# A vision transformer block: patch weights centred beforehand, epsilon additions on GpSimd, maxima written by ScalarE and GpSimd

## The diff under test

- The weights of the embedding are centred once, before the first image: from each row, `mult / TERMS` times the column sums (already made by TensorE) is taken off. The passes that took the mean off each image's sums (`hm`) go away, and `embedded` reads PSUM directly. The keys' transposes then wait for `ho` (the output hx) in the place of `hm`.
- The constants of the mean and the variance are put into the multipliers (column C_SQUARE), so that two scaled reads become one copy.
- The two epsilon additions of the layer norms go from VectorE to GpSimd, ahead of the power that GpSimd took already.
- The maxima are written by ScalarE (high half) and GpSimd (low half), not negated; the keys' rows are -1 in place of 1.
- TensorE's order: embed(2) ahead of maxima(9), embed(3) and squares ahead of maxima(10), maxima(11) behind context_turned. VectorE's order: the moments and the variance among the routing pieces, ahead of largest(10).

```diff
-            pool.memset(qks[:, :, :, HEADS:, 3, 0:2].rearrange("p a t h r -> p (a t) h r"), 1.0).then_inc(S["one"], 1)
+            pool.memset(qks[:, :, :, HEADS:, 3, 0:2].rearrange("p a t h r -> p (a t) h r"), -1.0).then_inc(S["one"], 1)
...
                 def rstd_2():
                     if on_d:
+                        pool.wait_ge(S["ln2_mv"], 2 * (d + 1))
+                        carried(pool)
+                        pool.tensor_scalar(mve[:, 1, :], mv[:, 1, :, 1], EPS, None, ALU.add).then_inc(S["ln2_var"], 1)
                         pool.wait_ge(S["ln2_var"], d + 1)
...
                 def rstd_1():
                     if on_a:
+                        pool.wait_ge(S["ln1_mv"], 2 * (a + 1))
+                        carried(pool)
+                        pool.tensor_scalar(mve[:, 0, :], mv[:, 0, :, 1], EPS, None, ALU.add).then_inc(S["ln1_var"], 1)
...
+                def maxima_low():
+                    if on_m:
+                        pool.wait_ge(S["m_hi"], m + 1)
+                        pool.tensor_tensor(qks[:, p, :, 0:HEADS, 3, 1], mx[:, :, :], qks[:, p, :, 0:HEADS, 3, 0], ALU.subtract).then_inc(S["m_lo"], 1)
...
                 rstd_0()
+                maxima_low()
                 noted()
...
+                def maxima_high():
+                    if on_m:
+                        act.wait_ge(S["s_max"], 12 * (m + 1))
+                        act.wait_ge(S["q_ps"], 2 * (m + 1))
+                        act.activation(qks[:, p, :, 0:HEADS, 3, 0], mx[:, :, :], ACT.Copy).then_inc(S["m_hi"], 1)
...
                 turned(on_c, "t2", c, 0, half7, "wo_ps", c)
+                maxima_high()
...
-                            wait(pe, S["hm"], 2 * (s + 1))
+                            wait(pe, S["ho"], 2 * (s + 1))
...
-                            pe.wait_ge(S["hm"], 2 * upto(s + 1))
+                            pe.wait_ge(S["ho"], 2 * upto(s + 1))
...
                 logits()
+                embed(2)
                 maxima(9)
-                embed(2)
-                maxima(10)
-                maxima(11)
-                context_turned()
                 embed(3)
                 squares()
+                maxima(10)
+                context_turned()
+                maxima(11)
                 prefix()
                 context_out()
...
+            dve.wait_ge(S["gs"], 1)
+            dve.scalar_tensor_tensor(out=wf[:, :, 0:D], in0=ps[0:KP, 7, 0:D].unsqueeze(1).broadcast_to([KP, KT, D]), scalar=cst[0:KP, C_CENTRE:C_CENTRE + 1],
+                                     in1=wf[:, :, 0:D], op0=ALU.mult, op1=ALU.add).then_inc(S["centred"], 1)
...
-                        dve.tensor_scalar(one[:, 0, :], acc[:, :, D], -1.0 / (TERMS * SCALE), None, ALU.mult).then_inc(S["stat"], 1)
-                        dve.tensor_scalar(one[:, 1, :], acc[:, :, D + 1], SCALE ** 2 / TERMS, None, ALU.mult).then_inc(S["stat"], 1)
+                        dve.tensor_copy(one[:, 0:2, :], acc[:, :, D:D + 2].rearrange("p t c -> p c t")).then_inc(S["stat"], 1)
...
-                def centred():
-                    if embeds(s):
-                        for t in range(2):
-                            dve.scalar_tensor_tensor(out=hm[:, t, :], in0=gsum[:, :], scalar=one[:, 0, t:t + 1], in1=acc[:, t, 0:D],
-                                                     op0=ALU.mult, op1=ALU.add).then_inc(S["hm"], 1)
...
-                            dve.scalar_tensor_tensor(out=hx[0:n, 1 - p, t, :], in0=hm[0:n, t, :], scalar=one[0:n, 3, t:t + 1], in1=brow[0:n, :],
+                            dve.scalar_tensor_tensor(out=hx[0:n, 1 - p, t, :], in0=acc[0:n, t, 0:D], scalar=one[0:n, 3, t:t + 1], in1=brow[0:n, :],
...
-                def minus_maxima():
-
-                    if on_m:
-                        dve.wait_ge(S["s_max"], 12 * (m + 1))
-                        dve.wait_ge(S["q_ps"], 2 * (m + 1))
-                        dve.tensor_scalar(qks[:, p, :, 0:HEADS, 3, 0], mx[:, :, :], -1.0, None, ALU.mult).then_inc(S["m_hi"], 1)
-                        dve.wait_ge(S["m_hi"], m + 1)
-                        dve.scalar_tensor_tensor(out=qks[:, p, :, 0:HEADS, 3, 1], in0=mx[:, :, :], scalar=-1.0, in1=qks[:, p, :, 0:HEADS, 3, 0],
-                                                 op0=ALU.mult, op1=ALU.subtract).then_inc(S["m_lo"], 1)
...
                 mean1()
                 keys(1)
-                variance1()
                 rotate(0)
...
                 mean2()
-                variance2()
                 largest(1)
...
                 route(4)
+                moments()
+                route(5)
+                mean_squared()
+                route(6)
+                variance0()
                 largest(10)
-                route(5)
-                route(6)
+                route(7)
                 largest(11)
-                route(7)
-                minus_maxima()
-                moments()
                 route(8)
-                mean_squared()
-                variance0()
-                centred()
                 route(9)
                 route(10)
                 route(11)
                 embedded()
...
     c[:KP, C_MULT] = mult
+    c[:KP, C_SQUARE] = mult * (SCALE ** 2 / TERMS)
+    c[:KP, C_CENTRE] = mult / -TERMS
```

More of the change, by code:

```diff
@@ L41 @@
 STEPS = 30
-C_ID, C_TRI, C_COS, C_SIN, C_MULT, C_TOKN, C_VALID, C_FAR, C_SLOT, C_IOTA = 0, 128, 256, 1024, 1792, 1793, 1795, 1797, 1799, 1807
-N_CONST = 1816
+C_ID, C_TRI, C_COS, C_SIN, C_MULT, C_TOKN, C_VALID, C_FAR, C_SLOT, C_IOTA, C_SQUARE, C_CENTRE = 0, 128, 256, 1024, 1792, 1793, 1795, 1797, 1799, 1807, 1815, 1816
+N_CONST = 1817
 K_BLOCK, K_BEFORE, K_UPTO, K_IOTA, K_IOTA256, K_SEL, K_TAIL = 0, 128, 256, 384, 512, 640, 648
@@ L111, in build @@
         xs = sb("xs", [KP, 2, KT, GT], F16)
-        gsum = sb("gsum", [P, D])
         brow = sb("brow", [P, D])
@@ L115, in build @@
         xst = sb("xst", [P, 2, 4, 2])
-        hm = sb("hm", [P, 2, D])
         mhalf = sb("mhalf", [P, 2])
@@ L554, in _ @@
             pe.wait_ge(S["ones"], 4)
-            pe.wait_ge(S["rows"], 2)
+            pe.wait_ge(S["rows"], 1)
             def turn(name, half):
@@ L600, in squares @@
                         for t in range(2):
-                            pe.matmul(ps[:, 6, t * 256 + D + 1:t * 256 + D + 2], xss[:, t * P:(t + 1) * P], cst[0:KP, C_MULT:C_MULT + 1],
+                            pe.matmul(ps[:, 6, t * 256 + D + 1:t * 256 + D + 2], xss[:, t * P:(t + 1) * P], cst[0:KP, C_SQUARE:C_SQUARE + 1],
                                       start=True, stop=True).then_inc(S["acc"], 1)
@@ L815, in _ @@
             dve.wait_ge(S["wf"], KT)
+            dve.wait_ge(S["gs"], 1)
+            dve.scalar_tensor_tensor(out=wf[:, :, 0:D], in0=ps[0:KP, 7, 0:D].unsqueeze(1).broadcast_to([KP, KT, D]), scalar=cst[0:KP, C_CENTRE:C_CENTRE + 1],
+                                     in1=wf[:, :, 0:D], op0=ALU.mult, op1=ALU.add).then_inc(S["centred"], 1)
             dve.wait_ge(S["ones"], 2)
+            dve.wait_ge(S["centred"], 1)
             dve.tensor_scalar(wfs[:, 0, :, :], wf[:, :, :], SCALE, None, ALU.mult).then_inc(S["ones"], 1)
@@ L823, in _ @@
             dve.tensor_tensor(brow[:, :], ps[:, 6, 0:D], brow0[:, :], ALU.add).then_inc(S["rows"], 1)
-            dve.wait_ge(S["gs"], 1)
-            dve.tensor_scalar(gsum[:, :], ps[:, 7, 0:D], SCALE, None, ALU.mult).then_inc(S["rows"], 1)
-            dve.wait_ge(S["rows"], 2)
+            dve.wait_ge(S["rows"], 1)
             dve.tensor_copy(idh[:, :], ident).then_inc(S["wst"], 1)
@@ L857, in mean @@
                         dve.bn_aggr(mv[:, self.i, t, :], mvs[:, self.i, t, :]).then_inc(S[self.name + "_mv"], 1)
-                def variance(self):
-                    dve.wait_ge(S[self.name + "_mv"], 2 * self.n)
-                    dve.tensor_scalar(mve[:, self.i, :], mv[:, self.i, :, 1], EPS, None, ALU.add).then_inc(S[self.name + "_var"], 1)
             def step(s, p, half):
@@ L881, in moments @@
                         dve.wait_ge(S["acc"], 2 * (n0 + 1))
-                        dve.tensor_scalar(one[:, 0, :], acc[:, :, D], -1.0 / (TERMS * SCALE), None, ALU.mult).then_inc(S["stat"], 1)
-                        dve.tensor_scalar(one[:, 1, :], acc[:, :, D + 1], SCALE ** 2 / TERMS, None, ALU.mult).then_inc(S["stat"], 1)
+                        dve.tensor_copy(one[:, 0:2, :], acc[:, :, D:D + 2].rearrange("p t c -> p c t")).then_inc(S["stat"], 1)
                 def mean_squared():
                     if embeds(s):
-                        dve.wait_ge(S["stat"], 3 * n0 + 2)
-                        dve.scalar_tensor_tensor(out=one[:, 2, :], in0=one[:, 0, :], scalar=SCALE ** 2, in1=one[:, 0, :],
+                        dve.wait_ge(S["stat"], 2 * n0 + 1)
+                        dve.scalar_tensor_tensor(out=one[:, 2, :], in0=one[:, 0, :], scalar=1.0 / TERMS ** 2, in1=one[:, 0, :],
                                                  op0=ALU.mult, op1=ALU.mult).then_inc(S["stat"], 1)
@@ L892, in variance0 @@
                     if embeds(s):
```

(18 more changed lines are left out.)

## What the kernel has to compute

```python
# embedding
mu = jnp.mean(t, axis=-1, keepdims=True); var = jnp.var(t, axis=-1, keepdims=True)
tn = (t - mu) * jax.lax.rsqrt(var + EPS) * ln_gamma + ln_beta
h = jnp.einsum('bnp,pd->bnd', tn, W) + b
# attention on layernorm(h), with rotary positions on q and k
scores = jnp.einsum('bhqd,bhkd->bhqk', q, k) / np.sqrt(hd)
probs = softmax(scores); ctx = jnp.einsum('bhqk,bhkd->bhqd', probs, v)
h = h + (ctx @ W_out + b_out)
# experts on layernorm(h): routes = argmax, capacity 1.25 * N / E
probs = softmax(xf @ switch_w + switch_b)
out = where(keep, gelu(x @ w1[e] + b1[e]) @ w2[e] + b2[e], x) * max(probs)
```

## The kernel as it stood

| | |
|---|---|
| median of 3 executions | 2194.7 us (2192.97 to 2196.26) |
| span of the profiled execution | 2191.4 us |
| PE, TensorE matmul busy | 1777.3 us (81%) |
| DVE, VectorE busy | 1854.0 us (85%) |
| ACT, ScalarE busy | 1422.9 us (65%) |
| POOL, GpSimd busy | 1435.0 us (65%) |

### One profiled run, no edit

How to read it: one execution, slowest core, us unless ns; L and a number is a source line. 1 busy time by engine, 2 the same in 40 slices (tenths; PEclk the granted TensorE clock), 3 DMA queues, 4 the chain that set the end, 5 groups by cost and what they waited for, 6 DMA issues and landing times.

```text
span 2191.4 us, 69430 instructions
## 1 busy us (share of the span) xinstructions
PE 1777.3 (81%) x20250; PEld 1403.6 (64%) x20251; DVE 1854.0 (85%) x5077; ACT 1422.9 (65%) x2852; POOL 1435.0 (65%) x2247
## 2 busy tenths in 40 slices
PE   2588888888888888888888888888851159999998
PEld 2466666666666666666666666666631149999997
DVE  4599999999999999999999999999844956666664
ACT  0267777777777777777777777777632337777775
POOL 4457666666667666666666666666535737777775
PEclk9699999999999999999999999999965579999999
DMA  5121221221221221121122122121004412111110
GB/s 130 34 57 46 59 54 44 53 58 44 51 60 44 49 62 44 46 63 46 44 61 50 44 58 53 44 53 44 22 17 122 130 38 60 53 55 52 53 54 26
DMA packets 129572, 119.43 MB, mean 54 GB/s; under 512 B 11137, under 2 KB 123109, under 8 KB 129387
## 3 DMA queue, kind: packets, MB, share of 16 engines
q1 hardware_dynamic: 117124, 97.40, 19.1%
q0 software_dynamic: 12384, 21.21, 2.9%
HBM read 87.45 MB, written 35.59 MB: 56 GB/s over the span
## 4 chain that ended last, share of the span: by engine, by line
DVE 44%; PE 24%; issue 23%; DVEq 3%; DMA 2%; POOL 2%; ACT 1%; SPq 0%; POOLq 0%; ACTq 0%
DVE mx L929 10%; PE ps L1382 9%; PE ps L1398 8%; DVE xs L877 2%; DVE mvs L851 2%; DVE ra L934 2%; DVE qt L917 2%; DVE qk L945 2%; DVE rb L935 2%; PE ps L569 2%; DVE q2t L917 1%; DVE mve L861 1%; DVE qks L1070 1%; DVE hx L909 1%; PE ps L620 1%
## 5 line engine op out<-in xcount | busy, mean ns | idle before, releaser
L461 ACT ACTIVATE pt<-ps 128x394 f32<-128x394 f32 x768 | 354.1, 498 | 164.1 <-PE ps L620 152.3
L929 DVE TENSOR_REDUCE mx<-ps 128x2 f32<-128x394 f32 x768 | 411.7, 556 | 2.5 <-PE ps L699 2.1
L593 PE MATMUL ps<-wfs,xs 121*128 121x193 f16 x3072 | 305.2, 250 | 19.9 <-DVE xs L877 11.0
L620 PE MATMUL ps<-q2t,kms 128*128 128x197 f16 x1536 | 223.9, 250 | 86.9 <-DVE q2t L917 85.1
L593 PEld LDWEIGHTS ps<-wfs,xs 121*128 121x128 f16 x3072 | 262.7, 98 | 40.3 <-DVE xs L877 16.5
L569 PE MATMUL ps<-wst,t 128*128 128x192 f16 (+2 forms) x2560 | 281.8, 249 | 7.2 <-DVE rb L935 5.1
L699 PE MATMUL ps<-kms,qt 128*128 128x394 f16 x768 | 228.2, 334 | 30.7 <-DVE mx L929 24.6
L1507 DVE TENSOR_TENSOR hl<-hf,hh 128x512 f16<-128x512 f32 x171 | 118.9, 696 | 147.3 <-ACT hh L1304 147.3
L620 PEld LDWEIGHTS ps<-q2t,kms 128*128 128x128 f16 x1536 | 119.8, 97 | 171.4 <-issue 81.2
L576 PE MATMUL ps<-idh,qks 128*128 128x128 f16 x2304 | 188.7, 221 | 48.1 <-DVE hm L900 37.3
L569 PEld LDWEIGHTS ps<-wst,t 128*128 128x128 f16 x2560 | 190.2, 98 | 42.8 <-issue 6.5
(11 more groups left out here) (223 smaller groups left out, 4584.5 us busy)
## 6 DMA issues: line engine op xcount, KB each, us to landing
xb<-in_xt_dram SPq DMA_DIRECT2D x64, 741.1 KB
xr<-records SPq DMA_DIRECT2D x57, 196.0 KB, 2.5
hp<-hx SPq DMA_DIRECT2D x64, 96.0 KB
hr<-hp SPq DMA_DIRECT2D x64, 96.0 KB
f<-in_L_ffn_w_dram SPq DMA_DIRECT2D x8, 576.0 KB
wr<-in_wr_dram SPq DMA_DIRECT2D x1, 3630.0 KB
hp<-hx SPq DMA_DIRECT2D x64, 51.0 KB
hr<-hp SPq DMA_DIRECT2D x64, 51.0 KB
```

Of the source, the lines that this page charges most:

```text
L461: act.activation(pt[:, kt, 2 * g:2 * g + 2, :].rearrange("p c n -> p (c n)"), ps[:, 2 + u % 2, 0:2 * TOK], ACT.Exp, scale=HD ** -0.5).then ...
L593: last = pe.matmul(ps[:, 6, t * 256:t * 256 + D + 1], xs[:, a, k, t * P:(t + 1) * P], wfs[:, w, k, :], start=(k == 0 and j == 0), stop=(k ...
L620: last = pe.matmul(ps[:, 2 + u % 2, i * TOK:(i + 1) * TOK], kms[:, 1 - p, g, i, kt * P:(kt + 1) * P], q2t[:, g, 0:TOK], start=True, stop=True)
L929: dve.tensor_reduce(mx[:, q, 2 * g:2 * g + 2], ps[:, u % 2, 0:2 * TOK].rearrange("p (b n) -> p b n", b=2), AX.X, ALU.max).then_inc(S["s_ma ...
```

## A guess before measuring

VectorE bounds the image at 23.65 us; relieved of 3.9 us, TensorE's 20.6 us is the floor and the image takes 21.6 us. 2194.7 - 130 over about 64 images + 4 at the start gives about 2069 us, range 2025 to 2125.

## On the chip

The kernel now needs 4.6% less time.

The changed kernel takes 2094.3 us (median; 2091.2 to 2096.9), the kernel before 2195.5 us in the same comparison. The ratio is 0.9536, 95% interval 0.9522 to 0.9549: 4.6% faster, about 101 us.

A forecast was written before the change was run, and what follows sets the result against it.

The forecast's parts named there:

- a wait within them: Two epsilon additions per image on VectorE, 0.81 us each against 0.16 us for like operations, so holding a wait; 1.62 us saved.
- VectorE's sum: Per image, additions, centring, maxima's writes and small waits leave VectorE: 3.9 us in all, so VectorE alone would allow 19.7 us.
- the maxima's writes: Two writes of the maxima leave VectorE per image: 1.08 us, plus about 0.2 us of wait between them and with a merged copy.
- The new bound: Image stage: TensorE's 20.6 us becomes the floor, not reachable because of waits; the new image at 21.6 us, 2.0 us less.
- The allowance for waits: Image stage: q2t, the maxima's two buffers and the context's quotients still make TensorE wait, keeping the image above its 20.6 us.
- The half microsecond allowed for keys' transposes: The keys' transposes wait for hx, not hm, giving back about half a microsecond of the addition's saving.
- The order of embedding and maxima: maxima(9) now stands behind embed(2), 1.17 us, of which 0.5 us was counted as a wait of VectorE.
- The centring passes: Two centring passes per image leave VectorE: 0.81 us saved.
- Ahead of the images: Before the first image the centring of the weights waits for the column sums: about 4 us lost.
- The forecast's strongest way to slower: embed(2), embed(3) stall VectorE 2.34 us, GpSimd hops give back 1.62 us, hx wait 0.2 us: 2207 us; slower 0.04.

## Looking back

### Why the forecast was right in size and direction, and what it mis-sized

The forecast was 2069 us, within 2025 to 2125, faster with 0.94. Measured were 2094.3 us.

**Main cause: one addition of two elements per row that waited on VectorE for GpSimd.** With the two epsilon additions alone moved to GpSimd the kernel takes 2113.8 us against 2194.3 us, 81 us less, where the whole change gives 101 us. The work was not the point: with the additions left on VectorE and only GpSimd's subtraction of the pixels put behind its power, so that the two no longer meet, the kernel took 2114.8 us against 2195.9 us, and the first addition of each image, which had taken up to 1.48 us, took 0.17 us. VectorE bounded the step (busy 23.05 of 23.65 us), so the wait of about 1.26 us was paid in full in each of 64 images: 81 us. With that swap an image took 22.39 us, 1.26 us less, and VectorE's busy time fell by the same 1.26 us. The forecast had taken the additions at 1.62 us with "a wait within them", which was right. Taking the additions back in the changed kernel cost 61 us, so the parts do not simply add up.

The Trainium skill, SBUF — State Buffer, section Who interferes with whom, says that VectorE in a mode that uses both its ports, which a tensor_scalar with its operands in SBUF can enter, and GpSimd exclude each other for the whole instruction, and that the later one blocks entirely. The trace agrees: the addition ends 0.04 us after GpSimd's instruction and not before it. Which mode the addition ran in is in no row. The same section says that a VectorE instruction with two SBUF inputs contends with a GpSimd instruction that reads SBUF; the rotated sum `qk<-ra,rb` agrees: 0.55 us where it ran free, and 1.27 us in the changed kernel where it began 0.14 us behind the start of GpSimd's 0.99 us subtraction.

**VectorE's sum, in part luck.** The forecast took 3.9 us off the whole image of 23.65 us and left VectorE 19.7 us; busy it is 19.6 us. The two are not the same thing: 3.7 us (3.9 without the wait of 0.2 us) off the busy 23.05 us would be 19.3 us. And the collisions were rearranged, which the forecast did not have: the normalised rows `xn` fell from 0.68 to 0.375 us each and VectorE's subtraction of pixels `xs` from 1.31 to 1.01 us, while the rotated sum rose from 0.55 to 0.75 us. The price of the maxima's writes held more than their work, too: 1.08 us before, 0.56 us when both were put back into the changed kernel.

**The new bound: the mis-sized term.** The forecast put the image at 21.6 us, 1.0 us above TensorE's busy time. It is 21.98 us, 1.75 us above TensorE's 20.2 us. The image is thus 0.4 us longer than forecast, and with 64 images that is the 25 us by which the forecast was low. The allowance for waits was too small, and it was put together wrongly. The forecast named VectorE's copy `q2t`, the maxima's two buffers and the context's quotients as what still makes TensorE wait. TensorE had waited 1.46 us per image for `q2t` before (us in total over 34 images, times, longest us):

```profile
PE ps L620 <- DVE q2t L917: 49.6, 68, 1.2
```

That wait is gone from the kernel after, and the waits for ScalarE's and GpSimd's results, 0.4 to 0.6 us each, have come in its place. The half microsecond allowed for keys' transposes that wait for hx did not show either: with them waiting for `hm` again, and the mean taken off by image, the kernel was 4 us slower and not faster. Of the rest the runs show:

- The order of embedding and maxima was counted as 0.5 us of VectorE's wait. VectorE does wait 0.66 us per image for the product of maxima(9), and with the old order put back the kernel took 2059.3 us, 35 us or 0.55 us per image less. The size was near, but the way was longer than forecast: the last maximum came later after the ninth reduction (4.29 us against 3.10 us), and ScalarE, which now writes the maxima ahead of 3.0 us of pixel work, came to the keys' copy 0.74 us later, with TensorE waiting for it. That this way is what costs the 35 us is read from the traces and not shown by a run: with the maxima written by VectorE again, and so off ScalarE's list, the time stayed the same (2093.6 us), and TensorE then waited 0.77 us per image for hx.
- The centring passes (0.81 us) and the maxima's writes (1.08 us) were counted in full as VectorE's gain, down to TensorE's floor. In the changed kernel they are nearly worthless by themselves: with the mean taken off by image again the time rose by 4 us, close to the scatter, and with the maxima written by VectorE again it did not change (2093.6 us). VectorE had idle time for them by then. With the old order they do count: the additions alone gave 81 us, and everything but the new order gave 137 us.

**Ahead of the images** 4 us were forecast and 4.6 us measured.

**The forecast's strongest way to slower** had the two embedding products stall VectorE for 2.34 us and the hops over GpSimd give the additions' time back. VectorE waited 0.66 us, since it had other work to do meanwhile, and the additions' time was not given back.

What stays open: the order was changed on TensorE and on VectorE at once, and undone at once; which of the two costs the 35 us was not tried. Nor was the swap of GpSimd's list tried together with the change.

### What to carry to other kernels

A tiny VectorE instruction whose duration is several times that of its like, or spread within one line as from 0.17 to 1.48 us here, may hold a wait: lay GpSimd's timeline beside it, and if both end together, try first to swap an instruction of GpSimd's list before moving work. When the bounding engine is relieved, try each part alone and do not add up what was taken away: of 3.9 us taken from VectorE here, 1.7 us per image came through, and about 2.2 us with the old order (an estimate, 137 us and the 4.6 us of the start over 64 images). A reordering that brings one result earlier is judged by what it makes later: follow the delayed value through every in-order engine that now has it in its list.

### What the runs showed of the hardware

- An addition of 128x2 on VectorE takes 0.17 us alone and up to 1.48 us against a running GpSimd instruction; the profile counts the wait as busy.
- Whether an instruction is caught depends on when it starts: with the additions gone, `xn` fell from 0.68 to 0.375 us, and the rotated sum, which took 0.55 us, took up to 1.27 us, with no change to either instruction.
- The addition of 128x2 takes GpSimd 0.22 us and its power 0.72 us. The maxima of 128x24 take ScalarE 0.31 us and GpSimd 0.31 us. On VectorE the two writes took 0.57 and 0.51 us in the kernel before, and 0.29 and 0.27 us when they were put back into the changed kernel.
